# First experts of a four-layer kernel: expert-aligned units, coefficients multiplied into the tokens in PSUM

## The chip, the cores and the metric

The kernel runs on the eight cores of one Trainium2 chip. Each core computes the same four layers for its own 512 tokens of 128 channels; the cores don't talk to each other. The time is the device time of the slowest core in microseconds (us), and kernels are compared by medians of several runs.

Five engines of a core work side by side, each through its own list of instructions, and wait for each other by semaphores: TensorE (PE in the profile, with its weight loads as PEld) multiplies matrices and writes to PSUM, an accumulation memory of eight banks; VectorE (DVE) and ScalarE (ACT) do elementwise work and can read and write both PSUM and the main on-chip memory SBUF; GpSimd (POOL) does elementwise work on SBUF; SyncE (SP) issues transfers.

## The reference

Four layers, each an attention and a feed-forward part with a layer norm behind it. The change touches one part, the feed-forward of layer 0: eight experts of 352 hidden channels, of which each token uses two. With the routing weight of each chosen pair multiplied into the token before the expert sees it:

```python
scores = softmax(xf @ gate_w.T)
_, sel = top_k(scores + expert_bias, 2)
routed = xf[token_idx] * top_scores_sorted[:, None]
h = silu(xe @ w1[e]) * (xe @ w3[e])          # xe: the routed tokens of expert e
out = out + h @ w2[e] * m
```

The kernel computes every expert for every token; a token that an expert doesn't take has the coefficient 0 there.

## The kernel before

The stage of the first experts is `experts0_phase`. Tokens lie along the free dimension (512 columns), channels along the 128 partitions. The 8 x 352 hidden channels are put side by side and cut into 22 units of 128, so that some units belong to two experts. For each unit TensorE makes a gate and an up product (`first`), and later the product that goes back to 128 channels and is summed over all units in one PSUM bank (`second`). To keep precision, every operand is split into a high part and a low part, and each product is three matmuls (`product`: high by high, low by high, high by low, lines 737 to 739); so a unit is nine matmuls of 512 columns. ScalarE makes the high parts of weights (`split_hi`, line 981) and of the gated hidden values (`hi_part`, line 1004); GpSimd makes the low parts of most weights (line 1046), VectorE those of the hidden values (`lo_part`, line 1087).

The coefficient of a unit is a row per hidden channel: a matmul pair with a 0/1 matrix `pick` spreads the eight experts' coefficients over the 128 partitions (`coefficient_rows`, line 929). There are 14 kinds of units, so 14 pairs; ScalarE copies each result to SBUF (`rows_of`, line 998). VectorE multiplies gate and up of each unit by it (`scale`, lines 1082 and 1083), ScalarE applies Silu (line 1034), GpSimd multiplies gate by up (line 1054).

The order on each engine is written out by hand. The products of the first four units (`EARLY`) run before the coefficients are known; ScalarE copies them out of PSUM (lines 986 and 987). Behind the routing come the transposes of the coefficients (line 953), ten filler matmuls (`keep_clock_up`, line 73, on zeros), and then a loop in which `first(k)` and `second(k - 6)` alternate. Twelve more filler matmuls stand ahead of unit 6. `first(k)` waits until unit k - 2 has been scaled, as its two gate and two up banks are used in turn; `second(k)` waits for the low part of unit k. At the end come a table load on ScalarE (line 1039), the sum with the tokens (line 1124), transposes (line 972), 18 filler matmuls, and the norm. The weights are loaded by one transfer issued in the attention ahead.

## Time and profile before

| what | value |
|---|---|
| three runs | 479.4, 480.68, 481.18 us; median 480.68 |
| the profiled execution | 480.89 us |
| its span, slowest core (core 6) | 479.0 us |
| spans of the eight cores | 474.1 to 479.0 us |
| busy on core 6: PE, PEld, DVE, ACT, POOL | 90%, 58%, 61%, 55%, 34% of the span |
| stage of the first experts on core 6 | 93.3 to 177.2 us |

A profile is one execution, with the start and duration of every instruction. The page gives sums, and the views used below cut it: by core, by stretch of time, by line of the kernel and form of the instruction, or in order of time. A matmul row lasts longer than the step to the next one, since matmuls are pipelined: at full clock a matmul of 512 columns is recorded with about 0.39 us and the next starts 0.23 us later, at half clock it is 0.63 and 0.43. The granted clock (PEclk) is that of TensorE as a share of full speed. What stands in brackets behind a row is how long the engine had been idle and which instruction's end released it; for a weight load "issue" means that no such instruction is seen.

### The profile page before, as it was taken

How to read it: one execution, taken by the hardware profiler on the slowest of the kernel's cores; microseconds unless marked ns; L12 is line 12 of the kernel's file. 1: busy time of each engine (PE TensorE's matmuls, PEld its weight loads, DVE VectorE, ACT ScalarE, POOL GpSimd, SP SyncE). 2: the span in 40 equal slices, each digit the busy share in tenths (PEclk: the TensorE clock that was granted, in tenths of full speed). 3: DMA queues.
4: the chain of work that ended last, by engine and by line, in shares of the span. 5: the costliest groups of instructions: out<-in, count | busy, mean ns of one | idle time of the engine just before them, and what ended most of it. 6: DMA issues, size and time to landing. Idle time of an engine off the chain costs nothing. (4 is left out here: it accounts for less than half of the span.)

```text
span 479.0 us, 8728 instructions; the slowest of 8 cores (474.1 to 479.0 us)
## 1 busy us (share of the span) xinstructions
PE 428.8 (90%) x2286; PEld 276.2 (58%) x2301; DVE 293.1 (61%) x637; ACT 265.4 (55%) x499; POOL 163.7 (34%) x209
## 2 busy tenths in 40 slices
PE   7899999896999979899889989888889998879992
PEld 2664553453666637766547754564577754546761
DVE  6587771459699846666254214666667724656675
ACT  1477667286666615766647430373376762846670
POOL 4300002159699402023414301073224351755300
PEclk9999999999799989999999999999999999999996
DMA  7436910000000008350000002000648100000000
GB/s 217 146 71 194 316 48 1 1 1 1 1 1 0 3 0 263 97 213 2 2 1 1 1 2 82 0 2 0 212 112 293 68 2 2 1 1 0 3 0 22
DMA packets 17206, 28.53 MB, mean 60 GB/s; under 512 B 2660, under 2 KB 14448, under 8 KB 16520
## 3 DMA queue, kind: packets, MB, share of 16 engines
q1 hardware_dynamic: 16724, 27.26, 17.8%
q10 hardware_dynamic: 436, 0.73, 0.6%
q8 instruction: 21, 0.34, 0.3%
q14 instruction: 25, 0.20, 0.2%
HBM read 15.92 MB, written 0.26 MB: 34 GB/s over the span
## 5 line engine op out<-in xcount | busy, mean ns | idle before, releaser
L647 DVE TENSOR_REDUCE a_maxima<-a_banks 128x1 f32<-128x512 f32 (+1 forms) x160 | 95.9, 633 | 35.5 <-PE a_banks L326 25.2
L502 ACT ACTIVATE a_probs<-a_banks 128x512 f32<-128x512 f32 (+2 forms) x160 | 82.2, 564 | 34.1 <-PE a_banks L346 32.0
L323 PE MATMUL a_banks<-a_k_maskT,a_qT 128*128 128x512 f32 (+1 forms) x160 | 68.4, 432 | 0.0
L346 PE MATMUL a_banks<-a_q_shiftT,a_k_maskT 128*128 128x512 f32 (+1 forms) x192 | 65.2, 377 | 3.2 <-ACT a_q_shiftT L496 3.0
L548 POOL TENSOR_SCALAR_AFFINE_SELECT a_probs<-a_probs 128x128 f32<-128x128 f32 (+1 forms) x84 | 27.5, 332 | 65.6 <-ACT a_probs L502 64.3
L323 PEld LDWEIGHTS a_banks<-a_k_maskT,a_qT 128*128 128x128 f32 x160 | 30.4, 190 | 22.7 <-issue 21.5
L364 PE MATMUL a_banks<-a_probs,v_heads 128*32 128x512 f32 (+3 forms) x384 | 39.0, 496 | 0.0
L346 PEld LDWEIGHTS a_banks<-a_q_shiftT,a_k_maskT 128*128 128x128 f32 x192 | 34.3, 190 | 8.1 <-issue 6.4
L73 PE MATMUL a_banks<-zeros 128*128 128x512 bf16 x132 | 34.2, 401 | 1.2 <-PEq L2115 0.8
L1054 POOL TENSOR_TENSOR m_up<-m_gate,m_up 128x512 f32<-128x512 f32 x21 | 29.6, 1414 | 7.9 <-ACT m_gate L1034 7.7
L1636 DVE TENSOR_TENSOR m_hid_lo<-m_hid_bank,m_hid_hi 128x512 fp32r<-128x512 f32 x32 | 21.6, 687 | 17.1 <-ACT m_hid_hi L1529 15.9
L1548 ACT ACTIVATE m_hid_bank<-m_hid_bank,m_b_sb 128x512 f32<-128x512 f32 x32 | 21.2, 664 | 14.8 <-PE m_hid_bank L739 14.7
L1046 POOL TENSOR_TENSOR m_w_lo<-weights,m_w_hi 128x384 fp32r<-128x384 f32 x20 | 25.8, 1297 | 9.9 <-ACT m_w_hi L981 9.9
L737 PE MATMUL m_out_bank<-m_hid_hi,m_w_hi 128*128 128x512 f32 x59 | 24.6, 416 | 3.6 <-DVE m_hid_lo L1087 1.8
L1004 ACT ACTIVATE m_hid_hi<-m_up 128x512 fp32r<-128x512 f32 x22 | 13.9, 631 | 19.4 <-PE m_out_bank L739 14.6
L738 PE MATMUL m_out_bank<-m_hid_lo,m_w_hi 128*128 128x512 f32 x59 | 23.7, 401 | 0.0
L739 PE MATMUL m_out_bank<-m_hid_hi,m_w_lo 128*128 128x512 f32 x59 | 23.6, 399 | 0.0
L326 PE MATMUL a_banks<-mask_qk_sb,ident_b_sb 128*128 128x128 f32 (+1 forms) x96 | 23.2, 242 | 0.0
L1087 DVE TENSOR_TENSOR m_hid_lo<-m_up,m_hid_hi 128x512 fp32r<-128x512 f32 x22 | 22.4, 1030 | 0.9 <-ACT m_hid_hi L1004 0.9
L73 PEld LDWEIGHTS a_banks<-zeros 128*128 128x128 bf16 x137 | 13.6, 102 | 15.9 <-issue 5.3
L1579 POOL TENSOR_TENSOR m_w_lo<-weights,m_w_hi 128x512 fp32r<-128x512 f32 x15 | 20.0, 1339 | 7.5 <-ACT m_w_hi L1522 5.8
L633 DVE RECIPROCAL a_r_sum<-a_banks 128x16 f32<-128x16 f32 x12 | 3.1, 256 | 28.4 <-PE a_banks L264 28.4
(360 smaller groups left out, 940.4 us busy)
## 6 DMA issues: line engine op xcount, KB each, us to landing
a_k_maskT<-zeros SPq DMA_DIRECT2D x9, 1024.0 KB, 8.1
weights<-in_m_w SPq DMA_DIRECT2D x1, 4224.0 KB, 16.8
weights<-in_m_w SPq DMA_DIRECT2D x2, 2048.0 KB, 12.5
a_k_maskT<-a_kT SPq DMA_DIRECT2D x36, 64.0 KB, 2.0
weights<-in_f_h SPq DMA_DIRECT2D x2, 1024.0 KB, 8.4
weights<-in_m_w SPq DMA_DIRECT2D x1, 960.0 KB, 4.6
a_tables<-in_rope ACTq DMA_DIRECT2D x1, 512.0 KB
a_tables<-in_rope SPq DMA_DIRECT2D x1, 512.0 KB, 4.0
```

The costliest lines, as they stand in the source:

```text
L73: nc.tensor.matmul(bank, const["zeros"][:, 0:P], const["zeros"][:, :], start=True, stop=True)
L323: m = nc.tensor.matmul(out, qT[g][:, t * P:(t + 1) * P], k_maskT[g][:, j:j + heads, 0:k_len[t]], start=True, stop=not on_pe)
L346: m = nc.tensor.matmul(bank, k_maskT[g][:, j, kt * P:(kt + 1) * P], q_shiftT[pair % 2][:, S - lens[kt]:S], start=True, stop=not masked_on_ ...
L364: m = nc.tensor.matmul(banks[R * j:R * j + R, ACC, S - lens[kt]:S], v_heads[:, kt, g * HG + j, :], probs[:, n % RING, at:at + lens[kt]], s ...
L502: nc.scalar.activation(probs[:, n % RING, 0:width], banks[:, st_bank[n], 0:width], ACT.Exp, scale=exp_scale).then_inc(exp_done, 1)
L548: nc.gpsimd.affine_select(first, first, pattern=[[0, len(at)], [1, P]], compare_op=ALU.is_ge, fill=0.0, base=0, channel_multiplier=-1).the ...
L647: m = V.tensor_reduce(maxima[pair % 2][:, t, blocks[0][1] % 2:blocks[-1][1] % 2 + 1], bank[:, 0:len(blocks) * k_len[t]].rearrange("p (j k) ...
L737: nc.tensor.matmul(out, wh[at_w], xh[at_x], start=start, stop=False)
L738: nc.tensor.matmul(out, wh[at_w], xl[at_x], start=False, stop=False)
L739: return nc.tensor.matmul(out, wl[at_w], xh[at_x], start=False, stop=stop)
L1046: nc.gpsimd.tensor_tensor(w_parts[1][:, k % WRING, :], raw[:, k, :], w_parts[0][:, k % WRING, :], ALU.subtract).then_inc(w_lo_pool, 1)
L1054: nc.gpsimd.tensor_tensor(up[k % RING][:, :], gate[k % RING][:, :], up[k % RING][:, :], ALU.mult).then_inc(gated_done, 1)
```

## The change

Each expert is padded with zeros from 352 to 384 hidden channels, so that there are 24 units of 128 and each belongs to one expert. The coefficients are no longer multiplied into gate and up of each unit: for each expert the tokens are multiplied by the expert's coefficient, in place in the PSUM bank that holds the spread coefficient (`tokens_scaled`, VectorE), split into a high part (`tokens_hi`, ScalarE) and a low part (`tokens_lo`, VectorE), and these are the operand of the three units' products. The products of expert 0 still start from the plain tokens and are scaled afterwards as before. Eight coefficient pairs are left. From unit 3 on Silu reads the gate bank, VectorE (no longer GpSimd) multiplies it into the up bank in PSUM, and high and low part are taken from there; there are three up banks, and one bank less for coefficients. Three units run early in place of four, `second` follows `first` by three units in place of six, and the tokens of the next expert are scaled behind the first unit of each expert. The high part of the transposed coefficients is written straight from PSUM, and the low part takes its operand from there too. The filler matmuls stand elsewhere: ten behind the first two coefficient pairs and four behind unit 4, in place of twelve ahead of unit 6.

The diff, cut to its core:

```diff
 
 
 E8 = 8
-HID0, UNITS0 = 352, E8 * 352 // P
+HID0, UNITS0 = 352, E8 * 3
...
 
-    w1, w3 = (a[f"L0_ffn_{n}"].transpose(1, 0, 2).reshape(D, UNITS0, P) for n in ("w1", "w3"))
-    w2 = a["L0_ffn_w2"].reshape(UNITS0, P, D).transpose(1, 0, 2)
+
+    w1, w3 = (np.pad(a[f"L0_ffn_{n}"], ((0, 0), (0, 0), (0, 3 * P - HID0))).transpose(1, 0, 2).reshape(D, UNITS0, P)
+              for n in ("w1", "w3"))
+    w2 = np.pad(a["L0_ffn_w2"], ((0, 0), (0, 3 * P - HID0), (0, 0))).reshape(UNITS0, P, D).transpose(1, 0, 2)
     out["m0_w"] = np.concatenate([w1, w3, w2], axis=2).reshape(P, -1)
...
+    out["m0_pick"] = np.kron(np.eye(E8, dtype=np.float32), np.ones((1, P), np.float32))
     out["m0_router"] = a["L0_ffn_gate_w"].T
     out["m0_bias"] = np.broadcast_to(a["L0_ffn_expert_bias"], (P, NT, E8)).reshape(P, NT * E8)
...
-        EARLY, LAG, RING, WRING, HRING, CRING = 4, 6, 6, 12, 4, 3
-        LO_LAG = 4
+
+        EARLY, LAG, WRING, HRING = 3, 3, 12, 4
...
-        coefT, coefT_parts = sb("coefT", [E8, S]), parts("coefT", [E8, S])
-        xT, x_parts = sb("xT", [P, S]), parts("xT", [P, S])
...
-        gate, up = ring("gate", RING), ring("up", RING)
+        coefT_parts = parts("coefT", [E8, S])
...
+        x_parts = [parts(f"xT{i}", [P, S]) for i in range(2)]
+
+        silu = [sb(f"silu{i}", [P, S]) for i in range(3)]
+        early_up = [sb(f"early_up{i}", [P, S]) for i in range(2)]
         hid = [parts(f"hid{i}", [P, S]) for i in range(HRING)]
-        c_rows = ring("c_rows", CRING)
-        acc = gate[0]
+        c_rows = sb("c_rows", [P, S])
+        acc = silu[0]
...
-        g_bank, u_bank, c_bank = ([pb(f"{n}_bank{i}") for i in range(2)] for n in "guc")
-        misc, out_bank = pb("misc"), pb("out_bank")
-        y_banks = g_bank + u_bank
+        g_bank, u_bank = [pb(f"g_bank{i}") for i in range(2)], [pb(f"u_bank{i}") for i in range(3)]
+        misc, out_bank, c_bank = pb("misc"), pb("out_bank"), pb("c_bank")
+        c_of = (c_bank, misc)
+        y_banks = g_bank + u_bank[0:2]
...
             def first(k):
 
+                e = k // 3
                 wait_weights(pe, k)
-                if 2 <= k < EARLY + 2:
-                    pe.wait_ge(early_read, min(k - 1, EARLY))
-                elif k >= EARLY + 2:
-                    pe.wait_ge(scaled, k - 1)
-                for bank, at in ((g_bank, GATE), (u_bank, UP)):
-                    m = product(nc, bank[k % 2][:, :], w_parts, x_parts, (slice(None), k % WRING, at),
-                                (slice(None), slice(None)), True, True)
-                m.then_inc(hid_psum, 1)
-
...
+                if k % 3 == 0 and e:
+                    pe.wait_ge(xc_ready, e)
+                if k == 2:
+                    pe.wait_ge(early_read, 1)
+                elif k in (3, 4):
+                    pe.wait_ge(*((early_read, 2) if k == 3 else (early_scaled, 3)))
+                elif k > 4:
+                    pe.wait_ge(silu_done, k - 1)
+                x = x_parts[e % 2]
+                product(nc, g_bank[k % 2][:, :], w_parts, x, (slice(None), k % WRING, GATE), (slice(None), slice(None)),
+                        True, True)
+                if k > 4:
+                    pe.wait_ge(hid_lo, k - 2)
+                product(nc, u_bank[k % 3][:, :], w_parts, x, (slice(None), k % WRING, UP), (slice(None), slice(None)),
+                        True, True).then_inc(hid_psum, 1)
+
+            def coefficient_rows(e):
+
+                if e == 2:
+                    pe.wait_ge(c_rows_ready, 1)
+                    pe.wait_ge(c_used, 1)
+                elif e > 2:
+                    pe.wait_ge(xc_ready, e - 2)
                 for i, part in enumerate(coefT_parts):
-                    m = nc.tensor.matmul(c_bank[n % 2][:, :], pick[:, n, :], part[:, :], start=(i == 0), stop=(i == 1))
+                    m = nc.tensor.matmul(c_of[e % 2][:, :], pick[:, e, :], part[:, :], start=(i == 0), stop=(i == 1))
                 m.then_inc(c_psum, 1)
...
-            ahead = 0
+            coefficient_rows(0)
+            coefficient_rows(1)
+            keep_clock_up(nc, out_bank[:, :], const, 10)
             for k in range(EARLY, UNITS0 + LAG):
-                for _ in range(2):
-                    if ahead < KINDS and first_unit[ahead] <= k + 1:
-                        coefficient_rows(ahead)
-                        ahead += 1
-                if k == LAG:
-                    keep_clock_up(nc, out_bank[:, :], const, 12)
                 if k < UNITS0:
                     first(k)
-                if k >= LAG:
+                    if k % 3 == 0 and k // 3 + 1 < E8:
+                        coefficient_rows(k // 3 + 1)
+                if k >= LAG + EARLY:
                     second(k - LAG)
+                elif k == EARLY + 1:
+
+                    keep_clock_up(nc, out_bank[:, :], const, 4)
+                elif k == EARLY + 2:
+                    for early in range(EARLY):
+                        second(early)
             pe.wait_ge(acc_ready, 1)
...
+                nc.scalar.activation(silu[k][:, :], g_bank[k][:, :], ACT.Copy)
+                nc.scalar.activation(early_up[k][:, :], u_bank[k][:, :], ACT.Copy).then_inc(early_read, 1)
...
+                up = early_up[k] if k < 2 else u_bank[k % 3]
+                nc.scalar.activation(hid[k % HRING][0][:, :], up[:, :], ACT.Copy).then_inc(hid_hi, 1)
+
+            def tokens_hi(e):
+                act.wait_ge(xc_psum, e)
+                if e > 1:
+                    act.wait_ge(hid_psum, 3 * e - 3)
+                nc.scalar.activation(x_parts[e % 2][0][:, :], c_of[e % 2][:, :], ACT.Copy).then_inc(xc_hi, 1)
...
             nc.scalar.preload_act_table(ACT.Silu)
+            early(0)
+            early(1)
+            split_hi(4)
             act.wait_ge(*const["small_loaded"])
-            convert_picks(0)
-            for k in range(EARLY - 1):
-                early(k)
-                split_hi(5 + k)
+            nc.scalar.activation(pick[:, :, :], raw_pick, ACT.Copy).then_inc(pick_ready, 1)
+            split_hi(5)
...
-            nc.scalar.activation(coefT[:, :], misc[0:E8, :], ACT.Copy).then_inc(coefT_ready, 1)
-            early(EARLY - 1)
-            rows_of(0)
-            split_hi(EARLY + 4)
-            rows_of(1)
-            convert_picks(1)
-            for k in range(EARLY + 5, WRING):
+            nc.scalar.activation(coefT_parts[0][:, :], misc[0:E8, :], ACT.Copy).then_inc(coefT_hi, 1)
+            for k in range(6, 10):
                 split_hi(k)
-            ahead = 2
+            act.wait_ge(c_psum, 1)
+            nc.scalar.activation(c_rows[:, :], c_bank[:, :], ACT.Copy).then_inc(c_rows_ready, 1)
             for k in range(UNITS0):
-                while ahead < KINDS and first_unit[ahead] <= k + 2:
-                    rows_of(ahead)
-                    ahead += 1
-                act.wait_ge(scaled, k + 1)
-                nc.scalar.activation(gate[k % RING][:, :], gate[k % RING][:, :], ACT.Silu).then_inc(silu_done, 1)
-                if k >= 1:
+                if k < EARLY:
+                    act.wait_ge(early_scaled, k + 1)
+                    source = silu[k]
+                else:
+                    act.wait_ge(hid_psum, k + 1)
+                    act.wait_ge(gated_done, k - 2)
+                    source = g_bank[k % 2]
+                nc.scalar.activation(silu[k % 3][:, :], source[:, :], ACT.Silu).then_inc(silu_done, 1)
+                if k == 0:
+                    tokens_hi(1)
+                else:
                     hi_part(k - 1)
-                if WRING <= k + 7 < UNITS0:
+                if k >= 3 and k % 3 == 0 and k // 3 + 1 < E8:
+                    tokens_hi(k // 3 + 1)
+                if k < 2:
+                    split_hi(WRING - 2 + k)
+                elif k >= 5 and WRING <= k + 7 < UNITS0:
                     split_hi(k + 7)
...
-            for k in range(WRING):
-                if not w_on_dve(k):
-                    split_lo(k)
-            for k in range(UNITS0 - 1):
...
-                nc.gpsimd.tensor_tensor(up[k % RING][:, :], gate[k % RING][:, :], up[k % RING][:, :],
-                                        ALU.mult).then_inc(gated_done, 1)
-                if WRING <= k + 5 < UNITS0 and not w_on_dve(k + 5):
-                    split_lo(k + 5)
+            for k in range(2, UNITS0):
+                split_lo(k)
...
-            def scale(k):
-
-                dve.wait_ge(c_ready, kind_of[k] + 1)
-                if k < EARLY:
-                    dve.wait_ge(early_read, k + 1)
-                    g, u = gate[k], up[k]
-                else:
-                    dve.wait_ge(hid_psum, k + 1)
-                    g, u = g_bank[k % 2], u_bank[k % 2]
-                if k >= RING:
-                    dve.wait_ge(hid_lo, k - RING + 1)
-                c = c_rows[kind_of[k] % CRING]
-                V.tensor_tensor(gate[k % RING][:, :], g[:, :], c[:, :], ALU.mult)
-                V.tensor_tensor(up[k % RING][:, :], u[:, :], c[:, :], ALU.mult).then_inc(scaled, 1)
+            def tokens_scaled(e):
+                dve.wait_ge(c_psum, e + 1)
+                V.tensor_tensor(c_of[e % 2][:, :], xT[:, :], c_of[e % 2][:, :], ALU.mult).then_inc(xc_psum, 1)
...
+            def tokens_lo(e):
+                dve.wait_ge(xc_hi, e)
+                V.tensor_tensor(x_parts[e % 2][1][:, :], c_of[e % 2][:, :], x_parts[e % 2][0][:, :],
+                                ALU.subtract).then_inc(xc_ready, 1)
...
+            def gated(k):
+                dve.wait_ge(silu_done, k + 1)
+                V.tensor_tensor(up_of(k)[:, :], silu[k % 3][:, :], up_of(k)[:, :], ALU.mult).then_inc(gated_done, 1)
...
-                V.tensor_tensor(hid[k % HRING][1][:, :], up[k % RING][:, :], hid[k % HRING][0][:, :],
+                V.tensor_tensor(hid[k % HRING][1][:, :], up_of(k)[:, :], hid[k % HRING][0][:, :],
...
+            dve.wait_ge(coefT_hi, 1)
+            V.tensor_tensor(coefT_parts[1][:, :], misc[0:E8, :], coefT_parts[0][:, :],
                             ALU.subtract).then_inc(coefT_parts_ready, 1)
-            for k in range(UNITS0):
-                scale(k)
-                if k >= LO_LAG:
-                    lo_part(k - LO_LAG)
-                if WRING <= k + 5 < UNITS0 and w_on_dve(k + 5):
-                    split_lo(k + 5)
-            for k in range(UNITS0 - LO_LAG, UNITS0 - 1):
-                lo_part(k)
-
...
+            dve.wait_ge(early_read, 2)
+            tokens_scaled(1)
+            dve.wait_ge(c_rows_ready, 1)
+            V.tensor_tensor(silu[0][:, :], silu[0][:, :], c_bank[:, :], ALU.mult).then_inc(early_scaled, 1)
+            V.tensor_tensor(silu[1][:, :], silu[1][:, :], c_bank[:, :], ALU.mult).then_inc(early_scaled, 1)
+            V.tensor_tensor(early_up[0][:, :], early_up[0][:, :], c_bank[:, :], ALU.mult)
+            tokens_lo(1)
+            dve.wait_ge(hid_psum, 3)
+            V.tensor_tensor(silu[2][:, :], g_bank[0][:, :], c_rows[:, :], ALU.mult).then_inc(early_scaled, 1)
+            dve.drain()
+            gated(0)
+            V.tensor_tensor(early_up[1][:, :], early_up[1][:, :], c_bank[:, :], ALU.mult).then_inc(c_used, 1)
+            V.tensor_tensor(u_bank[2][:, :], u_bank[2][:, :], c_rows[:, :], ALU.mult)
+            dve.drain()
+            gated(1)
+            lo_part(0)
+            gated(2)
+            lo_part(1)
+            for k in range(EARLY, UNITS0):
+                gated(k)
+                lo_part(k - 1)
+                if k % 3 == 0 and k // 3 + 1 < E8:
+                    tokens_scaled(k // 3 + 1)
+                if k % 3 == 1 and k // 3 + 1 < E8:
+                    tokens_lo(k // 3 + 1)
+            lo_part(UNITS0 - 1)
```

## Rows read from the trace of the kernel before

**Rows 1.** Cores: span and mean granted clock of TensorE, the two slowest cores

```profile
core 2: 478.0 us, clock 0.980
core 6: 479.0 us, clock 0.981
```

**Rows 2.** Windows of core 6: busy us of each engine, stages of the first experts

```profile
core 6: us, PE busy (x) PEld busy (x) DVE busy (x) ACT busy (x) POOL busy (x), PEclk, DMA share, GB/s
...
118.80:127.70 8.90, 8.85 (x22) 5.74 (x22) 6.59 (x10) 5.31 (x10) 5.88 (x4) 0.62 0.00 1
127.70:163.00 35.30, 35.30 (x141) 25.12 (x141) 31.46 (x41) 23.93 (x45) 30.62 (x24) 1.00 0.00 1
163.00:177.20 14.20, 10.99 (x41) 5.75 (x41) 8.32 (x22) 3.70 (x5) 2.18 (x2) 0.88 0.01 2
```

**Rows 3.** Timeline of core 6, fill: start us, us, engine, line, [idle before <-releaser]

```profile
101.45 0.19 DVE L798 TENSOR_TENSOR m_coef<-m_misc,m_best 128x32 f32<-128x32 f32 x1
...
103.36 2.32 PE L73 MATMUL m_out_bank<-zeros 128*128 128x512 bf16 x10
...
105.62 0.48 PE L929 MATMUL m_c_bank<-m_coefT_hi,m_pick 8*128 8x512 f32 x1
...
118.85 0.47 PE L737 MATMUL m_g_bank<-m_xT_hi,m_w_hi 128*128 128x512 f32 x1 [4.32 <-DVE m_up L1083]
```

**Rows 4.** Lines by form, VectorE and ScalarE: xcount | busy us, mean ns

```profile
L1082 DVE TENSOR_TENSOR m_gate<-m_g_bank,m_c_rows 128x512 f32<-128x512 f32 x18 | 12.4, 688 | 6.1 <-PE m_u_bank L739 6.0 <-DVE m_hid_lo L1087 0.2
L1083 DVE TENSOR_TENSOR m_up<-m_up,m_c_rows 128x512 f32<-128x512 f32 x4 | 6.2, 1561 | 0.0
L1596 DVE TENSOR_TENSOR m_misc<-m_misc,m_weighted 128x512 f32<-128x512 f32 x7 | 4.9, 699 | 0.6
L1034 ACT ACTIVATE m_gate<-m_gate 128x512 f32<-128x512 f32 x22 | 13.7, 623 | 1.0 <-DVE m_up L1083 0.4
L998 ACT ACTIVATE m_c_rows<-m_c_bank 128x512 f32<-128x512 f32 x14 | 8.2, 585 | 1.4 <-PE m_c_bank L929 1.3
L981 ACT ACTIVATE m_w_hi<-weights 128x384 fp32r<-128x384 f32 x22 | 10.7, 510 | 6.1 <-PEq L85 6.1
```

**Rows 5.** Windows of core 2, the same columns and stretches as in rows 2

```profile
118.80:127.70 8.90, 8.90 (x32) 6.17 (x32) 5.89 (x10) 5.77 (x12) 5.65 (x5) 0.88 0.00 0
...
163.00:177.20 14.20, 11.61 (x56) 6.99 (x55) 7.89 (x28) 2.54 (x4) 1.01 (x1) 1.00 0.10 31
```

**Rows 6.** Timeline: first transposes of this stage and the next, core 6, then core 2

```profile
93.34 0.63 PE L938 MATMUL m_misc<-ident_sb,x_sb 128*128 128x128 f32 x4 [0.93 <-PEq L85]
...
177.22 0.63 PE L264 MATMUL a_banks<-ident_sb,x_sb 128*128 128x128 f32 x4 [0.30 <-PEq L836]
...
92.07 0.63 PE L938 MATMUL m_misc<-ident_sb,x_sb 128*128 128x128 f32 x4 [0.93 <-PEq L85]
...
172.89 0.63 PE L264 MATMUL a_banks<-ident_sb,x_sb 128*128 128x128 f32 x4 [0.50 <-PEq L836]
```

**Rows 7.** Timeline of core 6, TensorE in the loop around one coefficient pair

```profile
144.87 0.40 PE L739 MATMUL m_out_bank<-m_hid_hi,m_w_lo 128*128 128x512 f32 x1
...
145.85 0.50 PE L737 MATMUL m_g_bank<-m_xT_hi,m_w_hi 128*128 128x512 f32 x1
...
147.81 0.40 PE L739 MATMUL m_out_bank<-m_hid_hi,m_w_lo 128*128 128x512 f32 x1
```

**Rows 8.** Timeline of core 6, the end of the stage

```profile
162.25 0.39 PE L739 MATMUL m_u_bank<-m_xT_hi,m_w_lo 128*128 128x512 f32 x1
...
165.37 1.28 ACT L1039 ACT_TABLE_LOAD   x1
...
168.01 0.69 DVE L1087 TENSOR_TENSOR m_hid_lo<-m_up,m_hid_hi 128x512 fp32r<-128x512 f32 x1 [0.88 <-ACT m_hid_hi L1004]
...
168.85 0.47 PE L737 MATMUL m_out_bank<-m_hid_hi,m_w_hi 128*128 128x512 f32 x1 [0.95 <-DVE m_hid_lo L1087]
```

**Rows 9.** DMA issues of the page: KB each, median us to landing

```profile
weights<-in_m_w SPq DMA_DIRECT2D x1, 4224.0 KB, 16.8
```

More of the change, by code:

```diff
@@ L819, in norm_rows @@
                                 ALU.subtract, ALU.mult).then_inc(written, 1)
-def units_of_experts(width, count):
-    owners = [tuple((u * P + i) // width for i in range(P)) for u in range(count)]
-    kinds = list(dict.fromkeys(owners))
-    return [kinds.index(o) for o in owners], kinds
 def experts0_phase(nc, semaphores, x_sb, weights, const, small, I):
@@ L985, in early @@
                 act.wait_ge(hid_psum, k + 1)
-                nc.scalar.activation(gate[k][:, :], g_bank[k % 2][:, :], ACT.Copy)
-                nc.scalar.activation(up[k][:, :], u_bank[k % 2][:, :], ACT.Copy).then_inc(early_read, 1)
-            def convert_picks(half):
-                kinds_of_half = slice(half * KINDS // 2, (half + 1) * KINDS // 2)
-                nc.scalar.activation(pick[:, kinds_of_half, :], raw_pick[:, kinds_of_half, :],
-                                     ACT.Copy).then_inc(pick_ready, 1)
-            def rows_of(n):
-                act.wait_ge(c_psum, n + 1)
-                if n >= CRING:
-                    act.wait_ge(scaled, last_unit[n - CRING] + 1)
-                nc.scalar.activation(c_rows[n % CRING][:, :], c_bank[n % 2][:, :], ACT.Copy).then_inc(c_ready, 1)
+                nc.scalar.activation(silu[k][:, :], g_bank[k][:, :], ACT.Copy)
+                nc.scalar.activation(early_up[k][:, :], u_bank[k][:, :], ACT.Copy).then_inc(early_read, 1)
             def hi_part(k):
@@ L1008, in _ @@
             nc.scalar.activation(xT[:, :], misc[:, :], ACT.Copy).then_inc(xT_ready, 1)
-            for k in range(1, 5):
+            for k in range(1, 4):
                 split_hi(k)
@@ L1114, in _ @@
[L1114 to L1122 removed]
+            dve.wait_ge(coefT_hi, 1)
+            V.tensor_tensor(coefT_parts[1][:, :], misc[0:E8, :], coefT_parts[0][:, :],
+                            ALU.subtract).then_inc(coefT_parts_ready, 1)
```

45 lines of the change are left out of this document (13 added, 32 removed).

## Prediction

> **What bounds the kernel now.** I first read how the eight cores stand [rows 1]: the time is that of the slowest, core 6 (479.0 us), and core 2 is next (478.0). The profiled execution took 480.89 us, 1.9 more than its span, and the median of the three runs is 480.68; the sum below is made against 480.89. Then I cut the first experts' stage of core 6, which runs from 93.3 to 177.2, into stretches [rows 2]. From 127.7 to 163.0 TensorE is busy 35.30 of 35.30 us at full clock: the loop is bound by TensorE, and whatever VectorE, ScalarE and GpSimd lose or gain there costs nothing as long as they keep up. From 118.8 to 127.7 TensorE is also never idle, but the granted clock is 0.62: three quarters of the stretch ran at 1.2 GHz in place of 2.4. In the last stretch it is 0.88 and TensorE has gaps. So three things can move the end of this stage: TensorE's work in the loop, how long the loop takes to fill, and the two clock drops.
>
> The timeline shows where the fill goes [rows 3]. The coefficients leave VectorE at 101.64, the first coefficient rows are multiplied at 105.62, and the first product of unit 6 starts at 118.85 after 4.32 us of idle TensorE: VectorE is scaling gate and up of units 0 to 4, two instructions a unit, and those whose operands all lie in SBUF take 1.56 us while GpSimd works, against 0.69 from PSUM [rows 4]. The clock falls right after that idle time. On core 2 the drop is shorter (0.88 in the same stretch) and there is none at the end of the stage, where core 6 has 0.88 [rows 2, 5]; four of the eight cores (1, 5, 6, 7) drop at the end and four don't. The stage, from its first transpose to that of the next attention, takes 83.88 us on core 6 and 80.82 on core 2 [rows 6].
>
> **Loop work of TensorE.** A unit is nine matmuls. The next unit's start follows from 145.85 to 147.81 plus one step of 0.233: 2.1 us at full clock [rows 7]. A pair of coefficient matmuls sits between 144.87 and 145.85, where 0.23 would do: 0.75 us each, switching included. Before: 22 x 2.1 + 14 x 0.75 = 56.7 us. After: 24 units (the padded 32 columns of each expert are multiplied too) and 8 pairs: 24 x 2.1 + 8 x 0.75 = 56.4. In work it is a wash: four pairs of what is saved pay the zeros.
>
> **Do the others keep up?** Per expert of three units VectorE now has three gates, three low parts and the scaling and low part of the tokens: 8 x 0.69 = 5.5 us. ScalarE has three Silu (0.62), three high parts and one copy from PSUM (0.58) and, in 12 of the units, a weight split (0.51): 3 x 1.71 + 0.58 = 5.7 us [rows 4], and it stands about 1.5 us per expert waiting for VectorE to scale the next expert's tokens, behind that unit's gate and low part. TensorE needs 3 x 2.1 + 0.75 = 7.05. Gate, low part and scaling read or write PSUM in place; the trace has a VectorE instruction with PSUM in and out at 0.70 [rows 4], so I take 0.69. From below the bound is the same; from above it is the 1.56 of a contended SBUF operand, but 18 of the PSUM form averaged 0.69 with GpSimd busy beside them, so I stay at 0.69. The up bank is now held until the low part has read it, and the up half of a unit waits for the low part three units back. Counted from the start of an expert's first Silu: gate to 1.4, low part of the unit before 2.0, next tokens scaled 2.6, their high part on ScalarE 3.2, a split 3.6, Silu of the second unit 4.3, its gate 5.0, low part of the first 5.6. TensorE asks for that one at 6.15 (a pair, three second products, two and a half first ones, less the 0.2 by which it is ahead): margin some 0.5 us. So the loop costs 0 beyond its work. GpSimd loses its 21 gates and keeps the weights' low parts, five or more units ahead of their use; nobody waits for it.
>
> By the Trainium skill, VectorE: DVE Perf Modes (The TRN2 errata), a VectorE instruction with a PSUM source pays 120 fixed cycles against 58 from SBUF; at its 0.96 GHz that is an estimate of 0.065 us per instruction, and with a dozen of them in the fill the time would be 0.8 us later. Here the PSUM form takes 0.688 [rows 4] and an undisturbed SBUF one 0.69 [rows 8], so the measurement decides and the sum has nothing for it.
>
> **The fill, step by step (core 6's clock).** Three early units in place of four: TensorE is free when the coefficients come at 101.64, so the ten filler matmuls behind the transposes start at about 101.64 + 0.6 for hand-over and transposes = 102.25 in place of 103.36, 1.1 us sooner. The part conversions straight from PSUM save a cast of 0.4 us on VectorE, but lie under the filler (2.32 us): nothing. The two coefficient pairs then run from 104.5 to 105.7. Now a chain with hand-overs of 0.1 to 0.15 (168.70 to 168.85 is one [rows 8]): tokens times coefficient 106.5, early gate 0 scaled 107.1, Silu 107.8, high part of the tokens 108.35, low part 109.2, first product of unit 3 at 109.3. VectorE goes on with ten instructions at about 0.65 (gate 2, gated 0, two ups, gated 1, low 0, gated 2, low 1, gated 3, low 2); one or two of them have only SBUF operands and meet a GpSimd split, so one at 1.56: 116.4. That frees the up half of unit 5 (to 117.3); the three second products follow, to 119.4. The tokens of expert 2 are scaled only after low part 2: 117.0, their high part 117.65, Silu 4, high part 3 and low part 3 stand ahead of their low part: 120.2. Unit 6 starts at 120.3, against 118.85. With no contention it is 0.8 sooner; with two more contended instructions 1.7 later. TensorE's longest gap in this is about 1.4 us (107.9 to 109.3), where before it was 4.32: I expect no drop of the clock here.
>
> **From there to the end.** After: 18 first products of 1.4, 17 second ones of 0.7, five pairs of 0.75 = 40.85, so unit 23's products end at 161.15. Behind them: Silu, high part 22, the table load of 1.28, high part 23, low part 23 with hand-overs = 4.2, so the last second product starts at 165.35. Before: unit 21's products ended at 162.5, the last second product started at 168.85, 6.4 later, as GpSimd's last gates stood in that chain [rows 8]. The gain on core 6 is 3.5 us, and 3.4 of it is the clock drop (0.38 of 8.9 us); the rest nearly cancels: fill 1.45 later, 40.85 in place of 43.65 - 3.4 = 40.25 from unit 6 to the last unit's products, tail 2.2 shorter. On core 2 the stage was 3.06 shorter than on core 6; 1.5 of this is the drop at the end (0.12 of 14.2 us would be 1.7), the other 1.6 the shorter drop in the loop, so core 2 gains 3.5 - 1.6 = 1.9. At the end of the stage TensorE idles more than before (gaps of 0.8, 1.3 and 1.1 in 5 us), so I expect the drop there on most cores; it costs up to 1.5, as the 18 filler matmuls ahead of the next attention run at 1.2 GHz, and I take 1.1 (an estimate: an earlier drop covers fewer of them). Core 6 had paid it before, core 2 had not: core 2 becomes the slowest, 478.0 - 1.9 + 1.1 = 477.2. With 1.9 outside the span: 479.1, 1.8 under the profiled 480.89. Off the median, 478.9.
>
> **Edits at nothing.** The weights' load grows by 9%, from 16.8 us to some 18.3 [rows 9]; it goes out during the attention ahead, which ends at 93.34, and 1.5 us is all it could cost if it came last there. The pick matrix is converted in one piece on ScalarE, under the wait for the coefficients.
>
> **Rivals.** A) No drop at either end: core 2 ends at 476.1, and with no contended instruction in the fill 0.8 less; 477.4 in all. For it: gaps of under 1.5 us left four cores undisturbed. Against: more of them now. Chance 0.34. B) The clock falls in the fill too, since TensorE still has gaps there, from 107.9 to 117: between core 2's loss of 1.8 and core 6's 3.4 comes back on some core, 480.8. For it: the same kind of gaps dropped the clock on four cores at the end of the stage. Against: only one gap is over 1 us long. Chance 0.21. C) Slower: the loop stands at the up bank. If gate and low part took 1.56 in place of 0.69, the chain would be 1.7 longer, 1.2 past the margin, seven times: 8 us, 487. It decides from 0.5 us per expert on, and with 0.3 more, seven times, the kernel is no faster than before; half of the 1.2 gives 483. Against it: the 18 PSUM rows. Chance 0.10. Forecast, a drop at the end alone: 478.9 (its own range 478.0 to 480.2), chance 0.35.
>
> **How the numbers follow.** 0.5% is 2.4 us, about what a measurement of this kernel tells from no change: faster means under 478.3, slower over 483.1. A and a part of the forecast's spread lie below (0.38), the rest of the forecast and B between (0.49), C and the far end of B with a longer fill above (0.13). The range reaches from A with its best fill, 476.0, to B with the late fill (1.7), 482.5.
>
> **What would show it.** Right: unit 6's first product about 27 us after the stage's first transpose (25.5 before), granted clock near 1 in the 10 us around it, loop without gaps at 7.05 us per expert, last second product 4.2 us after unit 23. Wrong: first products waiting for a low part in the loop (C), matmuls at 0.63 in place of 0.40 in the fill (B), or VectorE instructions on PSUM well over 0.7.

## The result, and the profile after

| | time, us (median) | ratio to before, 95% interval |
|---|---|---|
| before | 479.52 | |
| after | 483.31 | 1.0062 [1.0047, 1.0078] |

The changed kernel is 0.6% slower; the forecast was 478.9, the range 476.0 to 482.5. Here and below, times are set beside runs of the kernel before on the same chip (medians of 479.5 to 479.7). The profiled execution took 481.76, the fastest of the eleven. The medians count every execution and the ratios leave out those in a slower state, with a lower granted clock on one die (493.15 and 518.27 of the eleven here, one of E2's twelve).

Cores of the kernel after (span, mean granted clock of TensorE), which answer to [rows 1]:

```profile
core 3: 480.2 us, clock 0.979
core 5: 479.6 us, clock 0.986
```

Windows of core 3 after, columns as in [rows 2]: the fill, the loop, the end of the stage:

```profile
105.30:118.30 13.00, 9.26 (x36) 5.40 (x35) 11.24 (x18) 8.13 (x16) 2.09 (x3) 1.00 0.01 3
126.60:159.20 32.60, 29.51 (x116) 20.81 (x117) 19.81 (x33) 17.93 (x36) 9.12 (x9) 1.00 0.00 1
170.20:178.60 8.40, 7.33 (x22) 3.15 (x22) 3.59 (x14) 0.00 (x0) 1.01 (x1) 0.61 0.00 1
```

The clock no longer falls in the fill (1.00 on all eight cores). But TensorE, which had no idle time in the loop of before (35.30 of 35.30 us, [rows 2]), is now idle 3.09 of 32.60 us, at full clock. The list of waits of TensorE on core 3 (total us, times, longest) names the cause in its first line:

```profile
PE m_g_bank L738 <- DVE m_xT_lo L1077: 6.4, 7, 1.5
PE a_banks L264 <- ACT a_outT L488: 3.5, 5, 1.0
```

Seven times, once for each expert from the second on, the first product of a new expert waits for the low part of its scaled tokens. The timeline of core 3 around unit 12 shows the chain (start us, us, engine, line; rows of other instructions left out):

```profile
128.35 0.60 ACT L1036 ACTIVATE m_silu<-m_g_bank 128x512 f32<-128x512 f32 x1 [1.75 <-PE m_u_bank L740]
128.84 0.59 ACT L1000 ACTIVATE m_hid_hi<-m_u_bank 128x512 fp32r<-128x512 f32 x1
129.05 0.70 DVE L1085 TENSOR_TENSOR m_u_bank<-m_silu,m_u_bank 128x512 f32<-128x512 f32 x1 [1.55 <-ACT m_silu L1036]
129.65 0.68 DVE L1089 TENSOR_TENSOR m_hid_lo<-m_u_bank,m_hid_hi 128x512 fp32r<-128x512 f32 x1
130.25 0.69 DVE L1073 TENSOR_TENSOR m_c_bank<-m_xT,m_c_bank 128x512 f32<-128x512 f32 x1
131.09 0.60 ACT L1006 ACTIVATE m_xT_hi<-m_c_bank 128x512 fp32r<-128x512 f32 x1 [1.65 <-DVE m_c_bank L1073]
131.58 0.52 ACT L987 ACTIVATE m_w_hi<-weights 128x384 fp32r<-128x384 f32 x1
132.00 0.59 ACT L1036 ACTIVATE m_silu<-m_g_bank 128x512 f32<-128x512 f32 x1
132.69 0.70 DVE L1085 TENSOR_TENSOR m_u_bank<-m_silu,m_u_bank 128x512 f32<-128x512 f32 x1 [1.75 <-ACT m_silu L1036]
133.29 0.68 DVE L1089 TENSOR_TENSOR m_hid_lo<-m_u_bank,m_hid_hi 128x512 fp32r<-128x512 f32 x1
133.55 0.40 PE L740 MATMUL m_out_bank<-m_hid_hi,m_w_lo 128*128 128x512 f32 x1
133.90 0.68 DVE L1077 TENSOR_TENSOR m_xT_lo<-m_c_bank,m_xT_hi 128x512 fp32r<-128x512 f32 x1
134.83 0.47 PE L738 MATMUL m_g_bank<-m_xT_hi,m_w_hi 128*128 128x512 f32 x1 [0.88 <-DVE m_xT_lo L1077]
```

The tokens' high part is ready at 131.69, and VectorE stands idle until 132.69; yet the tokens' low part (133.90) comes third after that, as in VectorE's list it stands behind the gate of the expert's second unit and the low part of its first. That gate waits for a Silu, which on ScalarE stands behind the tokens' high part and a weight split. Unit 9's first product starts at 126.55, unit 12's at 134.83, unit 15's at 143.10: 8.27 us per expert where I had 7.05. Only the last step is shorter: unit 18 starts at 151.36 and unit 21 at 159.22, 7.86 us, and there no weight split stands ahead of the Silu.

```profile
151.36 0.47 PE L738 MATMUL m_g_bank<-m_xT_hi,m_w_hi 128*128 128x512 f32 x1 [0.88 <-DVE m_xT_lo L1077]
...
159.22 0.47 PE L738 MATMUL m_g_bank<-m_xT_hi,m_w_hi 128*128 128x512 f32 x1 [0.47 <-DVE m_xT_lo L1077]
```

By the Trainium skill, TensorE: Matmul & The Clock Gate (Architectural detail: the array is 16× 32×32, not 1× 128×128), the queues of ScalarE and VectorE are strictly first in, first out; the idle microsecond beside an instruction that is ready agrees.

The other rows: lines by form on core 3 (xcount | busy us, mean ns | idle before), for [rows 4], and from the timelines of core 3 the fill, the end and the start of the next attention, for [rows 3, 6, 8]:

```profile
L1085 DVE TENSOR_TENSOR m_u_bank<-m_silu,m_u_bank 128x512 f32<-128x512 f32 x22 | 15.2, 692 | 20.5 <-ACT m_silu L1036 20.5
L1089 DVE TENSOR_TENSOR m_hid_lo<-m_u_bank,m_hid_hi 128x512 fp32r<-128x512 f32 x22 | 15.0, 683 | 1.1 <-ACT m_hid_hi L1000 1.1
```

```profile
91.21 0.63 PE L941 MATMUL m_misc<-ident_sb,x_sb 128*128 128x128 f32 x4 [0.93 <-PEq L85]
...
102.34 0.50 PE L932 MATMUL m_c_bank<-m_coefT_hi,m_pick 8*128 8x512 f32 x1
...
118.31 0.47 PE L738 MATMUL m_g_bank<-m_xT_hi,m_w_hi 128*128 128x512 f32 x1 [0.90 <-DVE m_xT_lo L1077]
...
164.87 0.39 PE L738 MATMUL m_out_bank<-m_hid_hi,m_w_hi 128*128 128x512 f32 x1
...
166.29 1.28 ACT L1047 ACT_TABLE_LOAD   x1
...
169.12 0.47 PE L738 MATMUL m_out_bank<-m_hid_hi,m_w_hi 128*128 128x512 f32 x1 [0.86 <-DVE m_hid_lo L1089]
...
170.16 0.69 DVE L1136 TENSOR_TENSOR m_silu<-m_out_bank,m_xT 128x512 f32<-128x512 f32 x1 [1.19 <-PE m_out_bank L740]
...
178.64 0.63 PE L264 MATMUL a_banks<-ident_sb,x_sb 128*128 128x128 f32 x4 [0.30 <-PEq L829]
```

The weights' load, for [rows 9], grew to 20.4 us (18.3 by the prediction); the stage starts no later for it (91.2 to 92.1 on the eight cores, 91.3 to 93.3 before).

```profile
weights<-in_m_w SPq DMA_DIRECT2D x1, 4608.0 KB, 20.4
```

"Sum-up" below is the sum of the experts' output with the tokens (170.16 in these rows). "Stage" is the time from the first transpose (91.21) to that of the next attention (178.64): 87.43 us here, 84.9 on the six cores without a clock drop at the end; before, 80.8 to 83.9 [rows 6].

### The profile page after: what moved, and what is told of

The parts are those of the page before. It is cut to its first block and busy times, and to the rows that moved or that the text cites. A ratio compares the mean times of both kernels' runs of the same rounds, so it can differ in the third digit from the quotient of the medians.

```text
span 480.2 us, 8743 instructions; the slowest of 8 cores (477.2 to 480.2 us)
## 1 busy us (share of the span) xinstructions
PE 429.6 (89%) x2309; PEld 277.4 (58%) x2309; DVE 281.9 (59%) x637; ACT 260.7 (54%) x494; POOL 131.6 (27%) x190
## 5 line engine op out<-in xcount | busy, mean ns | idle before, releaser
L73 PE MATMUL a_banks<-zeros 128*128 128x512 bf16 x137 | 32.9, 381 | 0.7 <-PEq L2127 0.6
L1054 POOL TENSOR_TENSOR m_w_lo<-weights,m_w_hi 128x384 fp32r<-128x384 f32 x22 | 22.5, 1031 | 39.0 <-ACT m_w_hi L987 39.0
L738 PE MATMUL m_out_bank<-m_hid_hi,m_w_hi 128*128 128x512 f32 x61 | 26.1, 427 | 2.6 <-DVE m_hid_lo L1089 1.7
L1085 DVE TENSOR_TENSOR m_u_bank<-m_silu,m_u_bank 128x512 f32<-128x512 f32 x22 | 15.2, 692 | 20.5 <-ACT m_silu L1036 20.5
L740 PE MATMUL m_out_bank<-m_hid_hi,m_w_lo 128*128 128x512 f32 x61 | 24.6, 403 | 0.0
L296 PE MATMUL a_banks<-zeros 128*128 128x384 bf16 (+1 forms) x64 | 19.7, 308 | 0.2 <-ACT a_k_maskT L455 0.2
L1036 ACT ACTIVATE m_silu<-m_g_bank 128x512 f32<-128x512 f32 x21 | 12.5, 596 | 13.6 <-PE m_u_bank L740 13.6
## 6 DMA issues: line engine op xcount, KB each, us to landing
weights<-in_m_w SPq DMA_DIRECT2D x1, 4608.0 KB, 20.4
```

Source lines behind the costliest of these rows:

```text
L73: nc.tensor.matmul(bank, const["zeros"][:, 0:P], const["zeros"][:, :], start=True, stop=True)
L738: nc.tensor.matmul(out, wh[at_w], xh[at_x], start=start, stop=False)
L740: return nc.tensor.matmul(out, wl[at_w], xh[at_x], start=False, stop=stop)
```

## The experiments

Theory: the place of the tokens' low part in VectorE's list makes the loop 8.27 us per expert. Rivals: the up bank (C of the prediction), the padding itself, the clock. All medians are in the table, the stages of cores that had no clock drop in the stage beside them (in E7 every core had one).

| label | kernel | us | ratio, 95% interval | stage, us |
|---|---|---|---|---|
| E1 | after, tokens' low part right behind the scaling | 475.74 | 0.9921 [0.9893, 0.9949] | 78.5 |
| E2 | E1, scaling ahead of the hidden low part | 477.72 | 0.9952 [0.9929, 0.9975] | 79.1 |
| E3 | after, one more ScalarE copy per expert | 486.80 | 1.0127 [1.0104, 1.0149] | 88.0 |
| E4 | before, 18 more fillers in the idle time | 477.57 | 0.9946 [0.9926, 0.9965] | 79.3 |
| E5 | E1, fillers at the end of the stage | 478.40 | 0.9969 [0.9957, 0.9981] | 78.5 |
| E6 | E5, table load behind the last high part | 475.93 | 0.9918 [0.9902, 0.9934] | 77.6 |
| E7 | after, without the fillers behind the pairs | 485.12 (one) | | |
| E8 | after, coefficients through SBUF | 484.29 (one) | | 86.1 |
| E9 | E5, fillers in the last experts' stage | 475.78 | 0.9917 [0.9902, 0.9932] | 78.5 |
| E10 | E6, the same fillers | 475.07 | 0.9902 [0.9889, 0.9915] | 77.65 |
| E11 | E4, the same fillers | 476.70 | 0.9934 [0.9918, 0.9951] | 79.3 |

**E1, the tokens' low part moved.**

```diff
                     tokens_scaled(k // 3 + 1)
-                if k % 3 == 1 and k // 3 + 1 < E8:
                     tokens_lo(k // 3 + 1)
```

> The changed kernel with one instruction moved: VectorE makes the low part of the next expert's tokens right behind the scaling of these tokens, instead of behind the gate of the expert's second unit and the low part of its first. Theory (the tokens' chain): an expert takes 8.27 us because that low part stands in VectorE's list behind two instructions that wait for a Silu; moved, it ends about 2 us sooner, before TensorE asks for it (1.22 us are missing), so the wait of TensorE for it goes, an expert takes its work of 7.05 us, and six experts give 6 x 1.22 = 7.3 us back: 476.0 us. Rival (the up bank, C of the prediction): the low parts of the hidden rows come no sooner by this, the period stays above 8 us and the time at 483. Rival (the padding itself): 24 units in place of 22 are what costs; TensorE's waits shrink but the time stays at 482 or more.

475.74, close to the theory's 476.0, but with some luck: the stage without a drop became 6.4 us shorter (84.9 to 78.5), not 7.3, and where the rest of the 7.6 us came from is not settled. Windows of core 3 (as above, one expert and the rest of the loop), and from its list of waits what is left of the first line:

```profile
117.50:124.60 7.10, 7.10 (x30) 5.24 (x29) 5.18 (x9) 4.79 (x10) 2.17 (x3) 1.00 0.00 1
124.60:157.40 32.80, 32.80 (x136) 24.55 (x135) 23.33 (x37) 20.62 (x42) 10.00 (x10) 1.00 0.01 1
```

```profile
PE m_g_bank L738 <- DVE m_xT_lo L1077: 1.5, 1, 1.5
```

TensorE has no idle time in the loop again, and an expert takes 7.14 us. The timeline of core 3 gives the spare time that the prediction spoke of: Silu of unit 9, low part of unit 9, gate and up half of unit 12.

```profile
126.32 0.60 ACT L1036 ACTIVATE m_silu<-m_g_bank 128x512 f32<-128x512 f32 x1 [0.60 <-PE m_u_bank L740]
...
131.27 0.68 DVE L1089 TENSOR_TENSOR m_hid_lo<-m_u_bank,m_hid_hi 128x512 fp32r<-128x512 f32 x1
...
131.75 0.39 PE L738 MATMUL m_g_bank<-m_xT_hi,m_w_hi 128*128 128x512 f32 x1
...
132.44 0.40 PE L738 MATMUL m_u_bank<-m_xT_hi,m_w_hi 128*128 128x512 f32 x1
```

The low part ends at 131.95, 5.63 us after the Silu's start, 0.49 before the up half that needs it: the up bank is no bound, by the margin that was predicted. Both rivals fall: the 24 units are all still there.

**E2, the scaling ahead too.**

```diff
                 gated(k)
+                if k % 3 == 0 and k // 3 + 1 < E8:
+                    tokens_scaled(k // 3 + 1)
                 lo_part(k - 1)
                 if k % 3 == 0 and k // 3 + 1 < E8:
-                    tokens_scaled(k // 3 + 1)
                     tokens_lo(k // 3 + 1)
```

> As the kernel with the tokens' low part moved, and the scaling of the next expert's tokens stands ahead of the low part of the hidden rows as well (0.6 to 0.7 us sooner on VectorE). Theory: if TensorE's work bounds the loop once the low part is moved (7.05 us an expert), this adds nothing in the loop: 476.0 within 0.5. If ScalarE's list (which waits for the scaling and then holds a weight split and the Silu of the second unit behind it) has become the bound, each expert is up to 0.65 us shorter than with the first move alone, up to 4 us in all. Rival (up bank): the low part of the hidden rows comes 0.7 us later, and the time gets longer by as much per expert, 4 us.

Neither quite: an expert takes 7.13 us, so nothing is left to gain in the loop and the up bank costs nothing there. But in the fill, where low parts are late, unit 5's up half now waits 1.5 us for one (0.9 in E1), and unit 6 comes 0.6 later; two cores had a clock drop there as well, and four at the end of the stage. That makes 0.6 us of the 2.0 above E1; the profiled executions differ by 0.4 (476.89 and 476.45), and the rest is not settled.

**E3, a dose.**

```diff
                     tokens_hi(k // 3 + 1)
+                    nc.scalar.activation(spare[:, :], xT[:, :], ACT.Copy)
```

> The changed kernel with one more copy of 128x512 on ScalarE (0.6 us by the trace) behind the high part of each next expert's tokens, six in all, result unused. Theory (the tokens' chain): the copy stands ahead of the Silu on which VectorE's list waits before it makes the tokens' low part, so each expert is 0.6 us longer, 6 x 0.6 = 3.6 us: 486.9, and TensorE's wait at an expert's first unit grows from 0.9 to 1.5. Rival (padding or the clock costs the time, the tokens' chain is hidden): ScalarE has about 1.6 us of idle time per expert, and the time stays at 483.3.

486.80. From core 1 of this kernel, its list of waits and its lines by form:

```profile
PE m_g_bank L738 <- DVE m_xT_lo L1078: 9.6, 7, 1.5
```

```profile
L1043 ACT ACTIVATE m_spare<-m_xT 128x512 f32<-128x512 f32 x6 | 3.7, 624 | 0.0
```

The wait grows by 3.2 us, an expert takes 8.77. That is 0.50 per copy, 3.0 of the 3.5 us, and less than the copy's 0.624: ScalarE starts the next instruction 0.49 us after one of 0.60 (128.35 and the high part at 128.84 after). The kernel after holds a dose of its own: where the weight split is missing, the step of 8.27 is 0.41 shorter, and from the split's start to the next one it takes 0.42 (131.58 to 132.00).

**E4 and E7, fillers and the clock in the fill.** E4, on the kernel before, and E7, on the one after:

```diff
                 if k == LAG:
-                    keep_clock_up(nc, out_bank[:, :], const, 12)
+                    keep_clock_up(nc, out_bank[:, :], const, 30)
```

```diff
             coefficient_rows(1)
-            keep_clock_up(nc, out_bank[:, :], const, 10)
```

> The kernel before with 18 more filler matmuls (0.23 us each, 4.2 us) where TensorE stood idle for 4.32 us ahead of unit 6's first product. Theory: that idle time alone sets off the clock drop in the fill (0.62 over 8.9 us on core 6); filled, the granted clock stays at 1.0 there and the slowest core gains 1.6 to 3.4 us: about 477. This would be the part of the change's promised gain that is the clock's. Rival: the drop comes from the work before it or goes on elsewhere: 479.5.

> The changed kernel without the ten filler matmuls behind the first two coefficient pairs, so that TensorE's idle time ahead of unit 3's first product grows to over 2.3 us. If idle time of this size sets off the clock drop (rival B of the prediction, with the idle time of 4.3 us in the kernel before as the pattern), the granted clock in the stretch 14 to 37 us after the stage's first transpose falls from 1.00 to between 0.85 and 0.93 on some cores, and unit 6 comes up to 1.5 us later there. If it takes a longer idle time, the clock stays at 1.00 and unit 6 at 27.1 us. The loop, waiting 0.9 us per expert for the tokens, hides part of a drop; the time differs from 483.3 by less than 2 us either way.

Core 6 of E4, the stretch of [rows 2] that had 0.62 before, then core 0 of E7 behind the idle time ahead of unit 3 (windows, and the row of its timeline):

```profile
116.70:125.60 8.90, 8.86 (x35) 6.29 (x36) 8.05 (x12) 7.24 (x14) 7.67 (x5) 1.00 0.01 3
```

```profile
107.20:116.50 9.30, 9.03 (x24) 5.82 (x26) 7.66 (x12) 4.79 (x9) 1.53 (x2) 0.63 0.01 4
```

```profile
107.22 0.47 PE L738 MATMUL m_g_bank<-m_xT_hi,m_w_hi 128*128 128x512 f32 x1 [3.65 <-DVE m_xT_lo L1076]
```

Filled, the idle time costs no clock on any core, and the kernel before gains 2.1 us. With 3.65 us of idle time the clock falls on all eight cores of E7, but on cores 0 to 3 unit 6 comes 27.08 to 27.57 us after the first transpose, at most 0.5 later than the 27.1 of the kernel after, as the start of the loop waits for other engines anyway (0.90 us ahead of unit 6 in the kernel after). On cores 4 to 7 the granted clock was 0.81 in further stretches, some ahead of the fill, so neither the later unit 6 on two of them (up to 28.46) nor the 485.12 us of this run is put down to the fillers. So B's mechanism is real and the ten fillers keep it away, but in the fill it costs 0 to 0.5 us here, not B's 1.8.

**E8, the second part of the change undone.** ScalarE copies the coefficients to SBUF, VectorE casts and subtracts, as before:

```diff
-            nc.scalar.activation(coefT_parts[0][:, :], misc[0:E8, :], ACT.Copy).then_inc(coefT_hi, 1)
+            nc.scalar.activation(coefT[:, :], misc[0:E8, :], ACT.Copy).then_inc(coefT_hi, 1)
...
+            V.tensor_copy(coefT_parts[0][:, :], coefT[:, :])
+            dve.drain()
```

> The changed kernel with the second part of the change undone: the coefficients go from PSUM to SBUF first, and VectorE casts the high part and subtracts, as before. Theory: what it adds on VectorE (a cast of 0.4 us and its hand-over) lies under the ten fillers behind the transposes (2.3 us), so unit 3 still starts 16.1 us after the stage's first transpose and unit 6 at 27.1: no difference. Rival: the conversion is on the path to the first coefficient pair, and unit 3 comes 0.4 to 0.6 us later.

The timeline of core 3 shows the low part on the path to the first pair:

```profile
101.90 1.49 DVE L1108 TENSOR_TENSOR m_coefT_lo<-m_coefT,m_coefT_hi 8x512 fp32r<-8x512 f32 x1
...
103.54 0.46 PE L932 MATMUL m_c_bank<-m_coefT_hi,m_pick 8*128 8x512 f32 x1 [0.77 <-DVE m_coefT_lo L1108]
```

The rival holds: the first pair starts 11.98 us after the stage's first transpose (91.56 on this core) in place of 11.13, unit 3 at 16.94 in place of 16.13, unit 6 at 28.25 in place of 27.1. It is less the cast (0.43 us) than the subtraction: from SBUF, while GpSimd splits weights, it takes 1.49 us against 0.68 from PSUM (at 101.04 after). With 0.68 the low part would have ended at 102.58, about when the fillers do, so these 0.81 us are the delay (an estimate from the rows).

By the Trainium skill, SBUF — State Buffer (SBUF: two separate sides), a VectorE instruction with two SBUF inputs and a GpSimd one that reads SBUF exclude each other, so one waits for the other to end; the trace agrees, as GpSimd's four splits beside it take longer too, 4.32 us against 3.88.

**E5, E6, E9, E10, E11: the drops that are left.**

```diff
                 if k >= LAG + EARLY:
+                    if k == UNITS0 + 1:
+                        keep_clock_up(nc, c_bank[:, :], const, 3)
+                    if k == UNITS0 + 2:
+                        keep_clock_up(nc, c_bank[:, :], const, 3)
                     second(k - LAG)
...
+            keep_clock_up(nc, c_bank[:, :], const, 3)
             pe.wait_ge(acc_ready, 1)
```

> The kernel with the tokens' low part moved (475.7 us), with three filler matmuls (0.21 to 0.23 us each) in each of three waits of TensorE at the end of the stage: ahead of the last two second products (0.9 us each) and ahead of the four transposes (1.0 us). Theory: these idle stretches set off the clock drop at the end of the stage; it showed on four of eight cores and made the way from the sum-up to the next attention 7.3 to 7.7 us in place of 5.9. Filled, the granted clock stays 1.0 there on all cores, and the slowest core gains 1.5 to 1.9: 474. Rival: the drop is set off by something else, or the fillers delay the products behind them: 475.7 or a little more.

The stage was as the theory has it (clock 1.00 at its end on all cores; E1 had 80.4 to 81.05 on four), the time was not: 478.4, 2.7 above E1. Windows of core 5, the slowest (477.7), in the last experts' stage:

```profile
421.20:423.60 2.40, 0.21 (x1) 0.03 (x1) 1.30 (x2) 0.79 (x2) 0.01 (x1) 1.00 0.00 0
423.60:435.00 11.40, 11.40 (x27) 6.95 (x28) 4.76 (x7) 3.57 (x6) 3.72 (x4) 0.55 0.00 0
```

Three cores lost some 3 us there. E9 puts nine fillers into that idle time:

```diff
+                    wait_hi(pe, 7)
+                    pe.wait_ge(lo_ready, 8)
+                    keep_clock_up(nc, hid_bank[3][:, :], const, 9)
                     pe.wait_ge(base_read, 1)
```

> The kernel with the tokens' low part moved and fillers at the end of the first experts' stage (478.4 us, where 474 was expected), with nine filler matmuls (0.21 us each) also in the 2.2 us in which TensorE stands idle in the fill of the last experts' stage, some 420 us into the span. Theory: the fillers at the end did what they should (stage 78.5 us on all undisturbed cores), and the time was given back by another clock drop behind that idle time, 11 us long at 1.2 GHz on the three slowest cores, which stood at 304.7 to 305.2 us behind the stage where the others took 301.0 to 301.8. Filled, all cores take 301 to 302 and the time is 478.4 less 2.5 to 3.5: about 475. Rival: the drop comes there whatever stands in the idle time, or moves on again: 478.

475.78, and on core 5 the same stretch reads:

```profile
418.35:420.70 2.35, 2.12 (x11) 0.83 (x11) 1.29 (x2) 0.73 (x2) 0.00 (x0) 1.00 0.00 0
420.70:432.10 11.40, 10.71 (x41) 6.65 (x42) 6.03 (x9) 5.89 (x10) 3.75 (x4) 1.00 0.00 0
```

So the loss of E5 was that drop. Why it cost three cores of E5 some 3 us, and one of E1 2 us, is not settled. E6 moves `preload_act_table(ACT.Exp)` behind the last `hi_part` (and leaves out the middle fillers); E10 and E11 add E9's fillers to E6 and E4:

> As the kernel with the low part moved and fillers at the end, and ScalarE's table load (1.28 us) stands behind the last high part instead of ahead of it; the wait ahead of the last second product then closes, so no fillers stand there. Theory: the last gate ends about 1 us before the load does (160.34 against 161.32 on one core with the low part moved), so the last high part and all behind it come 0.9 to 1.0 us sooner, and the table is loaded under the sum-up: 473. Rival: the load then delays ScalarE's first work in the next attention, or the end of the stage hangs on the fillers: no gain over 474.

> As the kernel with the low part moved, fillers at the end of the stage and the table load behind the last high part (475.9 us), with the same nine fillers in the last experts' stage. Theory: its slowest cores (473.9 and 474.2) were those with the late drop (304.7 to 305.0 us behind the stage); the next ones stand at 473.3, late starts of the stage included, so 475.0 or, where no core starts late, 473. Rival: no change, 475.9.

> The kernel before with 30 fillers ahead of unit 6 (477.6 us) and the same nine fillers in the last experts' stage: what the loop of before gives once these two clock drops are gone, to be set beside the mended loop. Two cores with the late drop stood at 474.1 and 474.2, one with a drop at the end of the stage at 473.6. Theory: 0.5 to 1.0 less, about 477, and so 1 to 3 us above the mended kernels with the same fillers, since its stage is 79.3 us long without a drop where theirs is 78.5 and 77.6. Rival: the same time as those, in which case the change as mended is worth nothing by itself.

E6's stage is 0.9 shorter, as expected, but three cores lost 2 to 3.5 us by the late drop, and 475.93 is no better than E1. E10, where no core lost time there, has the lowest time: 475.07, 0.98% faster than before, though its interval overlaps those of E1, E6 and E9. The slowest core's span gains more (473.8 to 474.9 in E6's executions, 472.4 to 472.8 in E10's); E9 and E10 spend 2.1 to 2.8 us outside that span where E6 spends 1.5, and why is not known.

E9 against E11 compares the two loops, but not cleanly in time: E11 has no fillers at the end of its stage, and its core 5 still has a drop there (a stage of 80.8). The stages without a drop are the clean comparison: 78.5 to 79.3, so the mended change by itself is worth 0.8 us. The times, 475.78 to 476.70, point the same way, but their intervals overlap.

## Why the prediction was wrong

**The step that failed** stands at the end of "Do the others keep up?": "So the loop costs 0 beyond its work". The count itself was right for the instruction that it follows: low part of an expert's first unit ending 5.6 us after the first Silu's start, measured 5.62 (128.35 to 133.97) after and 5.63 in E1, and 0.5 of margin at the up bank. But it stopped one instruction short. VectorE's next one is the tokens' low part, which ends 6.23 after that Silu; the gate half of the next expert, which needs it, is due at 5.43 (131.75 less 126.32 in E1). Short by 0.80, and 0.25 of hand-over: 1.05, measured 8.27 - 7.14 = 1.13 per expert. I had looked at the new wait on the up bank alone, and not at the other new wait of the same unit, although the fill's count has just this wait ahead of unit 6 (120.2). Four steps at 1.13, the last at 7.86 - 7.14 = 0.72 and 1.05 at unit 6 make 6.3 us; the sum-up comes 6.3 later than in E1 (78.95 against 72.65 after the first transpose).

**Right in size:** loop work (7.05 per expert, 7.14 in E1, so padding and fewer pairs do cancel); PSUM instructions of VectorE at 0.69 (0.692 and 0.683), where the rule that was weighed had 0.065 us more for PSUM; the first pair 11.16 us after the first transpose (11.13), unit 3 at 15.96 (16.13), unit 6 at 26.96 (27.10), with one contended gate of 1.50; no drop in the fill; 4.2 us from the end of unit 23's products to the last second product (164.87 to 169.12: 4.25). Two slips of the working change nothing: the two added units take 4.2 us, 5.6 of the six saved pairs and not four; and A with its best fill comes to 477.0 by its own terms, not to the range's 476.0.

**Mis-sized:** the drop at the end was to strike most cores at 1.1 us, since TensorE was to idle more than before. It idles as long (0.86 ahead of the last second product, 0.95 before), and the drop struck two cores of the profiled execution (3 and 5, the slowest) at 2.5 (87.4 less 84.9). And "lie under the filler: nothing" was wrong of the conversions: by way of SBUF they end 0.8 us behind the fillers (E8), mostly by the slow subtraction, which it had not counted. The sum had the pairs at the right time all the same, since it counted the direct form.

**The rest.** With the failed step mended, E1 took 475.74, 3.2 under the forecast. Core 2 of the kernel before, on which I built, had 478.0 - 92.07 - 80.82 = 305.1 us behind the stage, where six of the others had 301.4 to 301.9 and one 302.0: a third clock drop, in the last experts' stage, that I took for fixed time (windows of core 2 before):

```profile
424.50:436.00 11.50, 11.50 (x28) 7.29 (x28) 4.76 (x8) 4.21 (x7) 3.71 (x4) 0.55 0.00 0
```

E1's slowest core had 301.4 behind the stage. So part of the miss was hidden by luck: in the profiled execution the stage took 87.4 us where the sum had 80.0 (80.82 - 1.9 + 1.1), 7.4 more, and 4.7 of that came back elsewhere, 3.5 of it because core 3 had 301.6 behind the stage and not 305.1, the rest by an earlier start (91.21 against 92.07) and 1.6 us outside the span against 1.9.

**The rivals.** C named the right kind of trouble (TensorE waits for a low part, a few tenths of a microsecond decide) at the wrong place, and asked for slow PSUM instructions; B was kept away by fillers, as E7 shows; A (no drop at either end, 477.4) is what the fillers of E5 and E9 made, in the mended loop.

## What to carry to other kernels

When a product gets two new waits, follow each to its instruction's place in the list of the engine that makes it, and compare the end with the time at which the product is due; one instruction further in the list made 6.3 us here, more than the whole change was to gain. An instruction that is ready can stand behind one that is not: put what another engine waits for ahead of it, where the engine would be idle anyway. And an eight-core time is that of the unluckiest core: split the slowest core's span into stages and compare each with the other cores before taking it as the base of a sum.

## What the runs showed of the hardware

In the profiled executions, idle stretches of TensorE of about 0.9 us each were followed by a clock drop at the end of the stage on four cores of E1 and two of the kernel after, while the other cores, with the same stretches, kept full clock; there was no drop on any core of E5, E6, E9 and E10, where they were filled or closed. A drop put off in one stage did not make the kernel faster until the next idle stretch was filled too (E5, E9). And filler matmuls left in the queue, 18 ahead of the next attention, are themselves what a drop lengthens: from the sum-up to the next attention it is 8.5 us on core 3 with it, 5.9 on core 0 without.
